# A six-layer transformer block on eight cores: front end on two DMA queues, a home of its own for one stream's expert activations, and a new order of the two streams

## The chip, the cores and the metric

The kernel runs on the 8 cores of one Trainium2 chip. Each core does the same work on its own 4 of the 32 batch rows, and no core talks to another. The time is that of the slowest core, in microseconds (us).

## What is computed

All arithmetic is fp32 unless said. With `x` of 32 x 64 x 128 (so T = 256 tokens on a core, D = 128):

```python
x = x + mamba(layernorm(x))            # in_proj, conv of 3, silu, selective scan over 16 states, gate, out_proj
x = x + xattn0(layernorm(x), ctx, mask)  # 16 heads of 64, keys and values from ctx
x = x + moe0(layernorm(x))             # 8 experts, top 2 of a softmax, silu(gate) * up, width 256
x = x + attn1(layernorm(x))            # 16 heads of 8, rope, causal
x = x + xattn1(layernorm(x), ctx)      # 16 heads of 8, causal
x = x + moe1(layernorm(x))             # 8 experts, top 2, relu, width 512
```

In the scan, `h = exp(delta * a) * h + delta * b * u` and `y = sum(h * c)`, with `delta = softplus(...)`. In both expert layers every expert is computed for every token, and the gate, zero outside the top two, weighs the results.

## The kernel before

The 256 tokens of a core are two streams, 0 and 1, of 128 tokens. `program(t)` lists the steps of stream t: `steps` (the rates and inputs of the scan), eight `scan` steps of two states each with `spread`, `decay`, `copy_c`, `weigh` and `add`, then `gate_y`, `mix`, and for each further layer `stats` and `norm` (layernorm) and its own steps. `norm` transposes the normalised tile on PE, and ACT copies it back as `xT`. The first cross attention is `queries0`, `scores0`, `max0`, `shift0`, `sum0`, `probs`, `values0`, `out0`. `context` makes the keys and values of the last cross attention. An expert layer is, for each expert, `up` (four 128x128 matmuls), `act`, and `down`, whose result DVE adds into `x_res`. The attentions of layers 4 and 5 are `scores1`, `max1`, `probs`, `values1`, `turn_out`, `out1`. `project1` and `rotate` precede the first of them.

Each engine is in order. Which stream's steps it runs next is written out by hand: `TURNS` has for each engine a list of counts, so many steps of stream 0, then so many of stream 1, and so on. Every handover between engines is a wait on a semaphore. `WARM` and the `WARM_` constants put filler matmuls on PE ahead of certain steps. Their results go nowhere.

Each stream has four PSUM banks, `at(t, 0)` to `at(t, 3)`. The weights come in packs, each by one DMA, all on the queue of SP, in the order of need. The queue of ACT carries only `b_dt` and the mask. The front end ahead of the lists is written out: layernorm 1, `in_proj`, the convolution on ACT and DVE, and `fuse_steps`, which multiplies two weight matrices into `w_step` (`w_xd`, `w_dt` of the pack `mamba`, bank 7, copied by DVE at L1153). The identity that PE needs for its transposes comes with the pack `lead`. POOL computes `rstd` (L863), clears `V1` (L903, L906) and in the scan multiplies by c (L882). In the expert layers the activations `hidden` of both streams lie in the tile `swept`, the scan's buffer.

## Time and profile before

| | us |
|---|---|
| three runs | 182.42, 183.8, 184.06 (median 183.8) |
| the profiled execution | 183.57 |
| span of its slowest core, core 3 | 181.8 |
| spans of all cores | 178.6 to 181.8 |
| busy in the span of core 3: PE | 159.1 (88%) |
| DVE | 120.8 (66%) |
| ACT | 71.8 (40%) |
| POOL | 37.4 (21%) |

The profile shows one execution on core 3. Its span runs from the first to the last instruction. The execution's own time is 1.8 us more than the span. A busy PE includes the fillers: 24.0 us of its 159.1 are matmuls of `warm`. The PE clock is given as granted share, 1.00 being 2.4 GHz and 0.50 being 1.2 GHz.

### The profile page before, as it was taken

Reading aid. Unit: us, or ns where it says so; the run is one execution under the profiler, and the core shown is the slowest. Engines: PE = TensorE matmul, PEld = TensorE weight load, DVE = VectorE, ACT = ScalarE, POOL = GpSimd, SP = SyncE. Lnnn points to the kernel's source line nnn. Section 1 sums busy time; section 2 is a strip of 40 time slices with the busy share of each in tenths; the row PEclk is TensorE's granted clock in tenths of the full one; section 3 lists DMA queues with packets and bytes.
Section 4 is the critical chain, followed back from the end, with each engine's and each line's share of the span. In section 5 each row is a group of like instructions: output and inputs, shape, how many; then the busy total and the mean of one; then the engine's idle time right before and its main releaser. Section 6 shows DMA issues by size and latency. Waiting matters only on the chain.

```text
span 181.8 us, 3639 instructions; the slowest of 8 cores (178.6 to 181.8 us)
## 1 busy us (share of the span) xinstructions
PE 159.1 (88%) x1415; PEld 124.8 (69%) x1415; DVE 120.8 (66%) x323; ACT 71.8 (40%) x184; POOL 37.4 (21%) x50
## 2 busy tenths in 40 slices
PE   7698789985899859898999997898788899999994
PEld 2377556673688537577999985445446498998994
DVE  2445799699999653652979999865263592676552
ACT  2165896337868114624223220115322173371120
POOL 1500165251576424061200020200202100100000
PEclk9879975999579999999999999999999999999999
DMA  4899999970000000000000000000000000000000
GB/s 71 254 331 342 350 317 392 321 278 15 0 4 0 0 0 4 4 2 4 0 0 2 4 0 0 4 0 0 4 0 0 5 0 0 5 0 0 4 0 29
DMA packets 2195, 12.47 MB, mean 69 GB/s; under 512 B 377, under 2 KB 1026, under 8 KB 1666
## 3 DMA queue, kind: packets, MB, share of 16 engines
q1 hardware_dynamic: 2032, 12.20, 20.5%
q8 instruction: 11, 0.18, 0.4%
q10 hardware_dynamic: 146, 0.03, 0.1%
q14 instruction: 6, 0.05, 0.1%
HBM read 12.11 MB, written 0.13 MB: 67 GB/s over the span
## 4 chain that ended last, share of the span: by engine, by line
PE 42%; issue 20%; DVE 11%; POOL 3%; ACT 2%; DVEq 0%; POOLq 0%
PE ps L425 40%; DVE swept L948 2%; POOL rstd L863 2%; DVE ps L940 2%; DVE xn L931 1%; PE ps L439 1%; POOL x_res L871 1%; POOL swept L882 1%; DVE scores L1015 1%; DVE row_max L1012 1%; ACT scores L791 1%; ACT probsT L795 1%; DVE stats L924 1%; ACT early L799 1%; PE ps L591 0%
## 5 line engine op out<-in xcount | busy, mean ns | idle before, releaser
L425 PE MATMUL ps<-xT,pack_moe 128*128 128x128 f32 x256 | 33.1, 277 | 0.0
L425 PEld LDWEIGHTS ps<-xT,pack_moe 128*128 128x128 f32 x256 | 30.6, 192 | 0.6 <-issue 0.5
L882 POOL TENSOR_TENSOR swept<-swept,c_copy 128x512 f32<-128x512 f32 x16 | 20.3, 1269 | 32.3 <-DVE swept L948 31.6
L425 PE MATMUL ps<-pack_moe,swept 128*128 128x128 f32 x192 | 26.2, 279 | 0.7 <-DVE x_res L1128 0.6
L425 PE MATMUL ps<-warm 128*128 128x512 bf16 x83 | 24.0, 407 | 1.2 <-DVE warm L1136 1.2
L425 PEld LDWEIGHTS ps<-pack_moe,swept 128*128 128x128 f32 x192 | 23.3, 192 | 1.6 <-issue 1.2
L755 ACT ACTIVATE decay<-late,pack_mamba 128x128 f32<-128x128 f32 x64 | 19.8, 391 | 3.7 <-DVE late L966 3.7
L425 PE MATMUL ps<-swept,pack_lead 128*128 128x256 f32 x64 | 19.8, 456 | 1.4 <-POOL swept L882 1.4
L948 DVE TENSOR_TENSOR_SCAN swept<-decay,ps 128x512 f32<-128x512 f32 x16 | 19.5, 1221 | 2.0 <-ACT decay L755 0.8
L863 POOL TENSOR_TENSOR rstd<-var_eps,half 128x1 f32<-128x1 f32 x12 | 6.6, 549 | 67.2 <-DVE var_eps L926 67.2
L425 PEld LDWEIGHTS ps<-swept,pack_lead 128*128 128x128 f32 x64 | 13.6, 225 | 6.5 <-POOL swept L882 3.6
L1128 DVE SCALAR_TENSOR_TENSOR x_res<-ps,gate,x_res 128x128 f32<-128x128 f32 x32 | 10.9, 348 | 8.3 <-PE ps L425 7.7
L737 ACT COPY xT<-ps 128x128 f32<-128x128 f32 x12 | 3.2, 265 | 29.5 <-PE ps L439 29.5
L425 PEld LDWEIGHTS ps<-warm 128*128 128x128 bf16 x83 | 8.3, 108 | 8.0 <-issue 3.1
L827 ACT ACTIVATE swept<-ps,pack_moe 128x128 f32<-128x128 f32 x32 | 9.0, 382 | 11.1 <-PE ps L425 11.1
L940 DVE TENSOR_TENSOR ps<-late,ps 128x512 f32<-128x512 f32 x16 | 11.1, 692 | 2.2 <-PE ps L425 1.8
L822 ACT ACTIVATE gated<-ps 128x256 f32<-128x256 f32 x16 | 6.0, 382 | 14.8 <-PE ps L425 14.8
L795 ACT COPY probsT<-ps 128x1024 f32<-128x1024 f32 x6 | 6.1, 1010 | 11.5 <-PE ps L591 11.5
L425 PEld LDWEIGHTS ps<-bc_split,sel 96*128 96x128 bf16 x64 | 5.1, 116 | 6.1 <-DVE ps L940 4.7
L439 PE MATMUL ps<-pack_lead,xn 128*128 128x128 f32 x12 | 3.9, 325 | 6.1 <-DVE xn L931 6.0
L425 PE MATMUL ps<-bc_split,sel 96*128 96x128 bf16 x64 | 6.2, 254 | 3.4 <-DVE ps L940 3.4
L1110 DVE TENSOR_SCALAR swept<-ps,pack_moe 128x128 f32<-128x128 f32 x32 | 8.9, 341 | 0.0
(153 smaller groups left out, 234.9 us busy)
## 6 DMA issues: line engine op xcount, KB each, us to landing
pack_moe<-in_moe SPq DMA_DIRECT2D x1, 4120.0 KB, 34.8
pack_moe<-in_moe SPq DMA_DIRECT2D x1, 3076.0 KB, 22.6
pack_attn<-in_attn SPq DMA_DIRECT2D x1, 1088.0 KB, 12.8
pack_keys<-in_keys SPq DMA_DIRECT2D x1, 1024.0 KB, 11.8
pack_mamba<-in_mamba SPq DMA_DIRECT2D x1, 673.0 KB, 7.8
pack_attn<-in_attn SPq DMA_DIRECT2D x1, 514.0 KB, 23.7
pack_attnx<-in_attnx SPq DMA_DIRECT2D x1, 385.0 KB, 13.4
pack_shape<-in_shape SPq DMA_DIRECT2D x1, 326.0 KB, 11.0
```

Source lines behind the costliest of these rows:

```text
L425: return pe.matmul(out_ap, lhsT, rhs, start=start, stop=stop)
L439: pe.transpose(at(t, norm_bank(l), P), xn[:, t, :], ident).then_inc(xnT_done[t], 1)
L755: ins = act.activation(decay[:, s % RING, i, c, :], delta[:, c, cols(t)], ACT.Exp, scale=a_neg[:, c, n:n + 1])
L795: act.copy(probsT[:, t].rearrange("p h q -> p (h q)"), banks(t, probs_bank(k))).then_inc(pT_ready[t], 1)
L822: act.activation(gated[:, t, e % RING, :], at(t, e % RING, C0 * P), ACT.Tanh, scale=0.5).then_inc(tanh_done[t], 1)
L827: ins = act.activation(hidden[:, t, e % RING, c, :], at(t, bank_slot(m, e) % RING)[:, c * P:(c + 1) * P], ACT.Relu, bias=b_1[:, e, c:c + 1])
L863: pool.tensor_tensor(rstd[:, t:t + 1], var_eps[:, t:t + 1], half[:, t:t + 1], ALU.pow).then_inc(rstd_ready[t], 1)
L882: pool.tensor_tensor(weighed[:, s % RING], state[:, s % RING], c_rows, ALU.mult).then_inc(hc_done[t], 1)
L940: dve.tensor_tensor(at(t, 2).rearrange("p (i c t) -> p i c t", i=PAIR, c=NC), du[:, :, cols(t)].unsqueeze(1).to_broadcast([P, PAIR, NC, P] ...
L948: dve.tensor_tensor_scan(state[:, s % RING].rearrange("p i c t -> p (i c t)"), decay[:, s % RING].rearrange("p i c t -> p (i c t)"), at(t, 2),
L1110: ins = dve.tensor_scalar(hidden[:, t, e % RING, c, :], at(t, bank_slot(m, e) % RING)[:, c * P:(c + 1) * P], b_1[:, e, c:c + 1], 0.0, ALU. ...
L1128: dve.scalar_tensor_tensor(x_res[:, t, :], at(t, 3, D), gate[:, t, e:e + 1], x_res[:, t, :], ALU.mult, ALU.add).then_inc(acc_done[t], 1)
```

## The change

**Front end.** The pack `lead` is gone. The identity is a tile of its own, which POOL fills with ones and cuts to the diagonal. `w_conv` and `b_conv` travel with `w_in`. `w_xd` and `w_dt` become the pack `steps`. ACT's queue issues `w_in` and `mamba` ahead of the two small loads, SP's issues `x`, `steps` and then the rest. POOL does all its clearing ahead of the first `rstd`. On PE the bias of stream 0's rates goes in ahead of `fuse_steps`, into bank 0 instead of 3, then come the scan's inputs (`step_inputs`), the rates, and the turned context. On DVE the skip term `y_sum` and the sign of `a_neg` move into `steps_of`, behind the split of b and c. ACT copies `ctxT` after the three steps of softplus.

**Banks.** `spread` writes bank 3 and the sum over states bank 0, the other way round than before. So stream 1's first spread goes to the bank of its rates, and waits for `delta_ready`.

**Home.** `hidden` becomes a list: stream 0's activations lie in the pack `keys0`, which is free by then, stream 1's in `weighed`. A wait on the scan's end is dropped.

**Order.** All four lists of `TURNS` are new.

```diff
 PACKS = {
-    "lead": (("ident", P), ("w_conv", NC * 3), ("b_conv", NC)),
-    "w_in": (("w_in", 2 * DI),),
-    "mamba": (("w_xd", NC * DI), ("w_dt", NC * DI), ("w_xbc", NC * 3 * 2 * N), ("a_log", NC * N), ("d_par", NC), ("k_scan", K_SCAN)),
+    "w_in": (("w_in", 2 * DI), ("w_conv", NC * 3), ("b_conv", NC)),
+    "steps": (("w_xd", NC * DI), ("w_dt", NC * DI)),
+    "mamba": (("w_xbc", NC * 3 * 2 * N), ("a_log", NC * N), ("d_par", NC), ("k_scan", K_SCAN)),
...
 TURNS = {
     "tensor": (
-        1, 2, 1, 3, 4, 1, 1, 1, 1, 1, 1, 1, 4, 1, 1, 3, 1, 1, 1, 3, 1, 8, 5, 1, 1, 1, 3, 3,
+        2, 3, 1, 1, 2, 1, 2, 1, 2, 2, 2, 1, 3, 5, 2, 3, 1, 8, 3, 1, 2, 1, 4, 2, 1, 1, 9, 1,
...
-        hidden = swept.rearrange("p k r i c t -> p (k r i c t)").rearrange("p (t r c i) -> p t r c i", t=NP, r=RING, c=C1)
+        hidden = [x.rearrange("p (r c i) -> p r c i", r=RING, c=C1) for x in
+                  (packs["keys0"][:, 0:RING * C1 * P], weighed.rearrange("p r i c t -> p (r i c t)"))]
...
             sp.dma_start(x_in[:], a["x"]).then_inc(x_loaded, 16)
-            load("lead")
-            load("w_in")
-            load("mamba")
+            load("steps")
...
+            def step_bias(t):
                 for m in range(NC):
+                    mm(ps[:, (0, 7)[t], m * P:(m + 1) * P], b_dt[:, m * P:(m + 1) * P], ones_row, m == 0, False)
+
+            def steps_of(t):
+
+                if t == 0:
+                    pe.wait_ge(loaded["mamba"], 16)
+                    pe.wait_ge(u_ready, NC)
+                    step_inputs(t).then_inc(bc_done[t], 1)
+                    pe.wait_ge(wstep_ready, 1)
+                    step_rates(t).then_inc(z_done[t], 1)
+                    turn_ctx()
...
                 if g == 0 and t == 1:
+                    pe.wait_ge(delta_ready[t], 1)
...
-                    ins = mm(at(t, 0)[:, i * P:(i + 1) * P], sel[:, n:n + 1].to_broadcast([96, P]), bc_split[:, cols(t)])
+                    ins = mm(at(t, 3)[:, i * P:(i + 1) * P], sel[:, n:n + 1].to_broadcast([96, P]), bc_split[:, cols(t)])
...
             in_proj()
+            pe.wait_ge(ones_set, ROW)
+            pe.wait_ge(small_loaded, 32)
+            step_bias(0)
             fuse_steps()
-            turn_ctx()
...
+            act.dma_start(packs["w_in"][:], a["w_in"]).then_inc(loaded["w_in"], 16)
+            act.dma_start(packs["mamba"][:], a["mamba"]).then_inc(loaded["mamba"], 16)
...
-            for t in range(STREAMS):
-                stats_root(t, 0)
+            pool.memset(ident, 1.0).then_inc(ones_set, 1)
+            pool.wait_ge(ones_set, 3)
+            pool.affine_select(ident, ident, [[1, P]], ALU.is_equal, 0.0, base=0, channel_multiplier=-1).then_inc(ones_set, 1)
...
             pool.wait_ge(ones_set, ONES)
+            for t in range(STREAMS):
+                stats_root(t, 0)
...
-                    elif e == 0:
-                        dve.wait_ge((hc_done, y_added)[t][1], STEPS)
```

The order as the engines see it, at three places. First PE in the front end, before: `pack_w_in` is `in_proj`, the x4 of `pack_mamba` is `fuse_steps`, `early` is first the bias `b_dt` and then `w_step`, `u_act,pack_mamba` is the scan's inputs.

```order
L425 MATMUL ps<-xT,pack_w_in 128x256 x4
L425 MATMUL ps<-pack_mamba 128x256 x4
L455 MATMUL ps<-pack_lead,ctx_in 128x128 x2
L425 MATMUL ps<-early 128x128
L425 MATMUL ps<-u_act,early 128x128 x2
L425 MATMUL ps<-early 128x128
L425 MATMUL ps<-u_act,early 128x128 x2
L425 MATMUL ps<-u_act,pack_mamba 96x128 x2
L425 MATMUL ps<-ctxT,pack_keys 128x256 x4
```

The same place now:

```order
L425 MATMUL ps<-xT,pack_w_in 128x256 x4
L425 MATMUL ps<-early 128x128 x2
L425 MATMUL ps<-pack_steps 128x256 x4
L425 MATMUL ps<-u_act,pack_mamba 96x128 x2
L425 MATMUL ps<-u_act,early 128x128 x4
L455 MATMUL ps<-ident,ctx_in 128x128 x2
L425 MATMUL ps<-bc_split,sel 128x128 x8
L425 MATMUL ps<-ctxT,pack_keys 128x256 x6
```

The scan's inputs moved from last to ahead of the rates, the bias ahead of `fuse_steps`, and the first spread ahead of the keys.

Second, PE at the end of the first cross attention, before: `pack_attn,early` is stream 0's `out0`, the two rows of `pack_attnx` are `context`, L591 is stream 1's `probs`, L439 is stream 0's `norm` 2, `probsT,V` is stream 1's `values0`, `xT,pack_moe` is stream 0's first `up`.

```order
L425 MATMUL ps<-pack_attn,early 128x128 x8
L425 MATMUL ps<-ctxT,pack_attnx 128x128
L425 MATMUL ps<-pack_attnx,ctxT 64x64 x4
L591 MATMUL ps<-pack_lead,scores 128x128 x8
L425 MATMUL ps<-warm 128x512 x3
L439 MATMUL ps<-pack_lead,xn 128x128
L425 MATMUL ps<-probsT,V 64x64 x32
L425 MATMUL ps<-xT,pack_moe 128x128 x4
```

The same place now:

```order
L425 MATMUL ps<-pack_attn,early 128x128 x8
L601 MATMUL ps<-ident,scores 128x128 x8
L425 MATMUL ps<-ctxT,pack_attnx 128x128
L425 MATMUL ps<-pack_attnx,ctxT 64x64 x4
L425 MATMUL ps<-probsT,V 64x64 x32
L425 MATMUL ps<-warm 128x512 x3
L439 MATMUL ps<-ident,xn 128x128
L425 MATMUL ps<-xT,pack_moe 128x128 x4
```

Stream 1's `probs` went ahead of stream 0's `context`, and stream 1's `values0` ahead of stream 0's `norm`.

Third, DVE where stream 0 has its first causal attention, before: the rows of `x_res` are stream 1's last `down` of the first expert layer, L924 to L931 its layernorm, L1051 and L1052 stream 0's `max1`, L1034 to L980 stream 1's `rotate`.

```order
L1128 SCALAR_TENSOR_TENSOR x_res<-ps,gate,x_res 128x128
L924 BN_STATS stats<-x_res 128x6
L925 BN_AGGR mean_var<-stats 128x2
L926 TENSOR_SCALAR var_eps<-mean_var 128x1
L931 TENSOR_SCALAR xn<-x_res,mean_var,rstd 128x128
L1051 TENSOR_REDUCE row_max<-ps 128x16
L1052 TENSOR_TENSOR scores<-ps,row_max 128x1024
L1034 SCALAR_TENSOR_TENSOR late<-ps,pack_attn,pack_shape 128x128 x2
L1038 TENSOR_TENSOR kT_0<-late 128x128
L980 TENSOR_TENSOR Kx<-kT_0,pack_shape 128x512
```

Around the same `max1` now (L1073, L1074), where L1119 and L1122 are stream 1's `act` and L1148 its `down`:

```order
L1119 SCALAR_TENSOR_TENSOR gated<-gated,ps 128x256
L1122 TENSOR_TENSOR swept<-gated,ps 128x256
L1148 SCALAR_TENSOR_TENSOR x_res<-ps,gate,x_res 128x128
L1073 TENSOR_REDUCE row_max<-ps 128x16
L1074 TENSOR_TENSOR scores<-ps,row_max 128x1024
L1119 SCALAR_TENSOR_TENSOR gated<-gated,ps 128x256
L1122 TENSOR_TENSOR swept<-gated,ps 128x256
L1148 SCALAR_TENSOR_TENSOR x_res<-ps,gate,x_res 128x128
```

Stream 0's first attention moved from behind stream 1's expert layer into the middle of it. Stream 0's eight experts come nearly alone ahead of it, where the two streams' experts alternated before.

## Rows read from the trace of the kernel before

**Rows 1.** Cores: the span of two cores and their mean granted clock.
```profile
core 0: 179.0 us, clock 0.990
core 3: 181.8 us, clock 0.953
```

**Rows 2.** Stretches, PE alone: stretch, its length, PE busy (count), clock, DMA.
```profile
128.00:150.00 22.00, 18.56 (x194) 1.00 0.01 2
150.00:180.00 30.00, 28.68 (x270) 1.00 0.01 3
```

**Rows 3.** Timeline of the front end, core 3: start, length, what, idle before it.
```profile
4.24 1.09 POOL L863 TENSOR_TENSOR rstd<-var_eps,half 128x1 f32<-128x1 f32 x2 [3.27 <-DVE var_eps L926]
...
5.28 1.09 POOL L903 MEMSET V<- 128x576 f32 x2
...
5.36 1.09 DVE L931 TENSOR_SCALAR xn<-x_in,mean_var,rstd 128x128 f32<-128x128 f32 x1 [0.18 <-POOL rstd L863]
...
7.92 3.64 PE L425 MATMUL ps<-xT,pack_w_in 128*128 128x256 f32 x8 [0.44 <-DMA pack_w_in<-in_w_in]
...
11.39 1.89 PE L425 MATMUL ps<-pack_mamba 128*128 128x256 f32 x8
...
13.32 0.69 DVE L1153 COPY early<-ps 128x512 f32<-128x512 f32 x1 [1.50 <-PE ps L425]
...
14.27 0.45 PE L425 MATMUL ps<-early 1*128 1x128 f32 x2 [0.77 <-DVE early L1153]
...
16.89 0.29 DVE L957 CAST bc_split<-ps 96x128 bf16<-96x128 f32 x1 [1.75 <-PE ps L425]
...
20.76 1.22 DVE L948 TENSOR_TENSOR_SCAN swept<-decay,ps 128x512 f32<-128x512 f32 x1 [0.81 <-ACT decay L755]
```

**Rows 4.** Timeline of stream 1's first scan step: its b product and PE's `gate_y`.
```profile
42.91 0.69 DVE L940 TENSOR_TENSOR ps<-late,ps 128x512 f32<-128x512 f32 x1
...
43.14 0.68 PE L425 MATMUL ps<-pack_shape,y_sum 128*128 128x128 f32 x4 [0.32 <-DVE y_sum L997]
```

**Rows 5.** Timeline from the first cross attention into the first expert layer.
```profile
80.14 1.09 PE L591 MATMUL ps<-pack_lead,scores 128*128 128x128 f32 x8
...
80.39 0.59 DVE L989 TENSOR_TENSOR V<-ps,pack_attnx 64x128 f32<-64x128 f32 x2 [0.49 <-PE ps L425]
...
84.13 1.16 PE L425 MATMUL ps<-xT,pack_moe 128*128 128x128 f32 x8
```

**Rows 6.** Timeline of PE, from the first expert layer to the second.
```profile
104.47 1.06 PE L425 MATMUL ps<-xT,pack_moe 128*128 128x128 f32 x8
...
105.81 1.06 PE L425 MATMUL ps<-xT,pack_moe 128*128 128x128 f32 x8
...
108.64 0.27 PE L439 MATMUL ps<-pack_lead,xn 128*128 128x128 f32 x1
...
115.53 0.33 PE L439 MATMUL ps<-pack_lead,xn 128*128 128x128 f32 x1
...
120.93 0.60 PE L425 MATMUL ps<-turn 128*128 128x256 bf16 x4 [0.42 <-DVE V L989]
...
129.36 0.33 PE L439 MATMUL ps<-pack_lead,xn 128*128 128x128 f32 x1 [1.25 <-DVE xn L931]
...
145.24 1.13 PE L425 MATMUL ps<-xT,pack_moe 128*128 128x128 f32 x8
```

**Rows 7.** Timeline of DVE, stream 1's last experts and stream 0's first attention.
```profile
104.23 0.35 DVE L1128 SCALAR_TENSOR_TENSOR x_res<-ps,gate,x_res 128x128 f32<-128x128 f32 x1
...
105.28 0.34 DVE L1128 SCALAR_TENSOR_TENSOR x_res<-ps,gate,x_res 128x128 f32<-128x128 f32 x1
...
110.08 0.61 DVE L1034 SCALAR_TENSOR_TENSOR late<-ps,pack_attn,pack_shape 128x128 f32<-128x128 f32 x2
...
113.38 0.35 DVE L1128 SCALAR_TENSOR_TENSOR x_res<-ps,gate,x_res 128x128 f32<-128x128 f32 x1
...
115.39 1.22 DVE L1051 TENSOR_REDUCE row_max<-ps 128x16 f32<-128x1024 f32 x1
```

More of the change, by code:

```diff
@@ L220 @@
 WARM_COLUMNS = 512
-WARM_BANK = {"gate_y": 0, "queries0": 2, "scores0": 0, "probs": 2, "values0": 0, "out0": 2, "up": 0, "project1": 0, "scores1": 1, "values1": 2,
+WARM_BANK = {"gate_y": 3, "queries0": 2, "scores0": 0, "probs": 2, "values0": 0, "out0": 2, "up": 0, "project1": 0, "scores1": 1, "values1": 2,
              "turn_out": 3, "out1": 0, "queries_x": 0}
@@ L261, in build @@
                 at += n
[L262 removed]
+        k_scan, kc = w["k_scan"], w["k_shape"]
+        ident = sb("ident", [P, P])[:]
         w_in = w["w_in"]
@@ L458, in fuse_steps @@
             def fuse_steps():
-                pe.wait_ge(loaded["mamba"], 16)
+                pe.wait_ge(loaded["steps"], 16)
                 for m in range(NC):
@@ L463, in fuse_steps, with step_rates, step_inputs @@
                 ins.then_inc(inproj_done, 1)
-            def steps_of(t):
-                if t == 0:
-                    pe.wait_ge(ones_set, ROW)
-                    pe.wait_ge(small_loaded, 32)
-                    pe.wait_ge(wstep_ready, 1)
-                    pe.wait_ge(u_ready, NC)
-                z = ps[:, (3, 7)[t], 0:NC * P]
+            def step_bias(t):
                 for m in range(NC):
-                    mm(z[:, m * P:(m + 1) * P], b_dt[:, m * P:(m + 1) * P], ones_row, True, False)
+                    mm(ps[:, (0, 7)[t], m * P:(m + 1) * P], b_dt[:, m * P:(m + 1) * P], ones_row, m == 0, False)
+            def step_rates(t):
+                for m in range(NC):
                     for c in range(NC):
-                        ins = mm(z[:, m * P:(m + 1) * P], w_step[:, c, m * P:(m + 1) * P], u_act[:, c, cols(t)], False, c == NC - 1)
-                if t == 0:
-                    ins.then_inc(z_done[t], 1)
+                        ins = mm(ps[:, (0, 7)[t], m * P:(m + 1) * P], w_step[:, c, m * P:(m + 1) * P], u_act[:, c, cols(t)], False,
+                                 m == NC - 1 and c == NC - 1)
+                return ins
+            def step_inputs(t):
                 bc = ps[0:96, 2, 0:P] if t == 0 else ps[0:96, 7, 2 * P:3 * P]
@@ L719, in _ @@
             fill(bank(2), WARM_START)
-            pe.wait_ge(loaded["lead"], 16)
+            pe.wait_ge(ones_set, IDENT)
             for t in range(STREAMS):
@@ L762, in steps_of @@
                 e = dt_e[:, :, cols(t)]
-                act.activation(e, ps[:, (3, 7)[t], 0:NC * P].rearrange("p (c t) -> p c t", c=NC), ACT.Abs).then_inc(soft_step[t], 1)
+                act.activation(e, ps[:, (0, 7)[t], 0:NC * P].rearrange("p (c t) -> p c t", c=NC), ACT.Abs).then_inc(soft_step[t], 1)
                 act.wait_ge(soft_step[t], 1)
@@ L767, in steps_of @@
                 act.activation(e, e, ACT.Ln, bias=1.0).then_inc(soft_step[t], 1)
+                if t == 0:
+                    act.wait_ge(inproj_done, 5)
+                    act.copy(ctxT[:], ps[:, 4, 0:T]).then_inc(ctxT_ready, 1)
             def context(t, k):
@@ L826, in up @@
                     for c in range(C1):
-                        ins = act.activation(hidden[:, t, e % RING, c, :], at(t, bank_slot(m, e) % RING)[:, c * P:(c + 1) * P], ACT.Relu,
+                        ins = act.activation(hidden[t][:, e % RING, c, :], at(t, bank_slot(m, e) % RING)[:, c * P:(c + 1) * P], ACT.Relu,
                                              bias=b_1[:, e, c:c + 1])
@@ L840, in _ @@
                 norm(t, 0)
-            act.wait_ge(loaded["lead"], 16)
+            act.wait_ge(loaded["w_in"], 16)
             for c in range(NC):
@@ L851, in _ @@
             act.preload_act_table_set("natural_log_exp_and_others")
-            act.wait_ge(inproj_done, 5)
-            act.copy(ctxT[:], ps[:, 4, 0:T]).then_inc(ctxT_ready, 1)
             act.wait_ge(loaded["mamba"], 16)
@@ L961, in steps_of @@
                 dve.tensor_tensor(bc_split[64:96, c], bc_res[64:96, c], bc_mid[64:96, c], ALU.subtract).then_inc(split_ready[t], 1)
-                z = ps[:, (3, 7)[t], 0:NC * P].rearrange("p (c t) -> p c t", c=NC)
+                if t == 0:
+                    for k in range(NC):
+                        dve.tensor_scalar(y_sum[:, k, :], u_act[:, k, :], d_par[:, k:k + 1], None, ALU.mult)
+                    dve.wait_ge(a_exp_ready, 1)
+                    dve.tensor_scalar(a_neg, a_exp[:], -1.0, None, ALU.mult).then_inc(setup, 1)
+                z = ps[:, (0, 7)[t], 0:NC * P].rearrange("p (c t) -> p c t", c=NC)
                 dve.wait_ge(soft_step[t], 3)
@@ L1141, in _ @@
                 norm(t, 0)
-            dve.wait_ge(loaded["lead"], 16)
+            dve.wait_ge(ones_set, IDENT)
             dve.tensor_copy(ident16[:], ident)
```

37 lines of the change are left out of this document (16 added, 21 removed), and 10 rows, old and new, of the table TURNS.

## The prediction

> **What bounds the kernel now.** I read the view of the cores first. The slowest core's span is 181.8 us at a mean clock of 0.953, another's is 179.0 us at 0.990 [rows 1]: 2.8 us of the time are clock, which this change doesn't touch by design. I work in the times of core 3. Then I read the stretches. From 150 us to the end PE is busy 28.68 of 30 us at clock 1.00, without a filler [rows 2]. That last stage is bound by PE's own work, and only a start of it at an earlier time shortens the kernel. From 128 to 150 us PE is busy 18.56 of 22 us [rows 2], but the timeline shows warm fillers there between almost all of its steps. This is the stage of the two causal attentions, and what bounds it is the round through the engines: scores on PE, maximum and shift on DVE, exponential on ACT, transposes on PE, copy on ACT, and so on. Last I read the timelines for the points at which one stage hands over to the next, since in each of them one engine's fixed order decides. The kernel's length is then a sum of five pieces: front end, first scan, second scan with the first cross attention, the stretch from the first `up` of the first expert layer (84.13) to the first `up` of the second (145.24, so 61.1 us long [rows 5, 6]), and the PE-bound rest.
>
> **Front end: 1.7 us gained.** Before, `in_proj` starts at 7.92, of which the last 0.44 is a wait for `w_in` [rows 3]. The second normalised tile took 1.09 us on DVE beside POOL's clearing of V, which also shows 1.09 for its two pieces [rows 3]. A DVE operation on 128x128 elsewhere takes 0.35 [rows 7]. The clearing now comes ahead of `rstd`, so this tile should be ready 0.7 us earlier, at 5.7. From its end (6.45) to a ready `in_proj` (7.48) there was 1.0 us, so `in_proj` starts near 6.8. The distance to `fuse_steps` was 3.47 us [rows 3], then come two pairs of bias matmuls of 0.45 [rows 3], which now stand ahead of it. `fuse_steps` starts at 11.2 and ends at 13.1, nearly where it ended before: on PE almost nothing is won. The gain is behind it. DVE waited 1.75 us for the scan's inputs until 16.89, since they were PE's last item [rows 3]. Now PE does them while DVE copies `w_step` (0.69 [rows 3]). After the copy and three small operations, which I estimate at 0.6, the split starts at 14.5 instead of 16.89. From its start to the first scan there were 3.87 us [rows 3]. To these is added the skip term, which stood in a gap and now stands on the path: 128x256 twice, as many elements as the copy of 0.69. So the first scan starts at 19.1 instead of 20.76.
>
> Bounds. `in_proj` took 3.64 us for eight passes, where `fuse_steps` took 1.89 for eight of the same shape [rows 3], so it ran at half the clock. An earlier or denser start that keeps the clock gives up to 1.7 us more. On the other side stands POOL. Its idle time of 3.27 us ends at 4.24 with `rstd` [rows 3]. Into it must go the fill of the identity, the diagonal cut, whose price no row shows, the 1.09 of the two large clearings and four small ones. I bound the cut from below by nothing and from above by the whole idle time, 3.27; in the second case `rstd` comes about 2 us late and the front end gains nothing or loses 0.3. I take a cut that fits, since the nearest thing in size, a POOL row of 128x576 clearing, is 0.55 each [rows 3].
>
> **Scans: 1.1 us lost.** The first scan's inner pace is set by DVE and doesn't change: the four copies of V are only placed one step later. At stream 1's first step something is lost. Its spread now goes to the bank of the rates, so it waits for `delta_ready`, and it stands behind `gate_y` on PE. Before, DVE's product with b started at 42.91, before PE's `gate_y` (43.14, 0.68 long [rows 4]). Now the product waits for `gate_y` and a spread of about that length: 43.1 + 0.7 + 0.6 = 44.3 or 1.4 us later. `mix` then no longer stands between two scan steps, which gives back 0.3. Behind the waiting product are queued all eight scan steps of stream 1 on DVE, and behind them POOL's and PE's parts. At the end of the scans the kernel is 0.6 us ahead.
>
> **Into the expert layer: 1.0 us lost, nothing won.** Before, `context` was done ahead of stream 1's `probs` (80.14), and DVE added its result at 80.39 [rows 5]. Stream 0's statistics stand behind this addition on DVE. Now `probs` of stream 1 go first. They wait for POOL, at 80.14 - 0.6 = 79.5, take about 0.95, and `context` with its handover another 1.0: the addition is at 81.4, so 0.6 us ahead has become 1.0 behind. From the addition to the first `up` there were 3.74 us [rows 5], which included `values0` of stream 1. This is now done ahead of it, which I estimate to save 0.6. First `up` at 84.5, against 84.13, which makes 1.0 lost in this piece: after the whole first half the kernel is 0.4 us behind. I choose this over the simpler sum of front end gains, since the fixed order eats them here.
>
> **Expert layer and attentions: 58.3 instead of 61.1 us.** Three parts.
> First, stream 0's experts almost alone. One `up` and one `down` take 1.34 us on PE (104.47 to 105.81), and the same on DVE 1.05 (104.23 to 105.28) [rows 6, 7], so PE sets the pace: 8 x 1.34 = 10.7. With stream 1's `out0`, `context`, `norm`, routing and first `up` in between (I estimate 3.9), 14.6. From a stream's last addition (113.38 [rows 7]) to its transposed tile (115.53 [rows 6]) there were 2.15, and in between stand stream 1's routing and its first `act`, 0.8: 17.5 us, where before stream 0's `norm` 3 came 24.5 after (108.64 [rows 6]).
> Second, stream 1's experts with stream 0's first attention inside. Here DVE sets the pace: 1.4 us from the transposed tile to its rotation (108.64 to 110.08), 3.0 for the rotations (110.08 to 113.38 less an addition [rows 7]), 8 x 1.05 less the first `act`, so 7.6, the maximum and shift of twice 1.22 [rows 7], 0.6 for the division, 2.15 for the layernorm, and 1 us for PE, which waits behind the maximum: 18.2. Stream 1's `norm` 3 then comes at 84.5 + 17.5 + 18.2 = 120.2, 4.7 us later than before (115.53 [rows 6]).
> Third, from there to the second expert layer. Before, 29.7 us (115.53 to 145.24 [rows 6]). Of these, 5.4 passed until stream 1's scores (120.93), then 8.4 in which stream 0's first attention ran its second half, and 15.9 from stream 0's `norm` 4 (129.36) [rows 6]. The 8.4 now shrink to the scores themselves, 1.2: 5.4 + 1.2 + 15.9 = 22.5 us.
> Together 58.2, taken as 58.3, a gain of 2.8. What is late next is stream 1: its own first attention starts 4.7 us later and still has to hide.
>
> **Rest: nothing.** PE-bound before [rows 2] and with the same matmuls. The home of its own for stream 0's activations costs nothing and gives nothing: the dropped wait was for a scan that ended 20 us before, and the same operations read and write the new tiles.
>
> **Sum.** -1.7 + 1.1 + 1.0 - 2.8 + 0.0 = -2.4. The profiled execution, 183.57 us with a span of 181.8, becomes 181.2. It lies 0.2 below the median of the runs, 183.8, so the forecast is **181.4 us**.
>
> **Rivals.**
> *Stream 1 doesn't hide* (slower). Stream 1's chain is late by 4.7 us at its `norm` 3. If from there its attention and stream 0's second one get in each other's way on DVE and ACT as the two do now, the stretch stays at 29.7 instead of 22.5, and the time is 188.6. The point from which it decides is 24.9: beyond that the kernel is slower than before. For it speaks that both maxima stand in a row on DVE and that PE waited 1.25 us for DVE at 129.36 [rows 6]. Against it, that stream 0 comes into this stretch a whole half attention further on. A milder form, half of the 7.2, gives 185.0.
> *The front end doesn't come* (no change). POOL's diagonal is slow, or the first tile lands late because two queues now share the engines. The gain of 1.7 is then gone and the time is 183.1; with 1 us of loss 184. For it speaks that all of layernorm 1 now hangs behind seven POOL instructions. Against it, that most of the gain comes from the order behind `fuse_steps`. The Trainium skill has a rule that speaks against this part of the change: DMA: Bandwidth & Descriptors, Rules for kernel authors, says that spreading DMAs over the issuing engines brings no bandwidth, as all run on the same 16 engines and interleave. By that rule `w_in` could come earlier only at the cost of `x`, and the front end would gain the missing `lead` alone; the trace's wait of 0.44 for `w_in` is all that a second queue can win, and my sum doesn't need more.
> *More than forecast*. The expert stretch runs without my allowances (57.3), `in_proj` keeps its clock, and core 3's dips, the 2.8 between rows 1, fall elsewhere or away: 177 to 179.5.
>
> **How the numbers follow.** Forecast and its neighbourhood, 179.5 to 182: 0.45. More: 0.15. Front end lost or the attention stretch a bit longer, 182 to 184: 0.24. Milder form of the first rival, 184 to 185.6: 0.06. The slower rival, above 185.6: 0.10. A measurement of this kernel can tell about 1% from no change, so 182.0 to 185.6 is the same. Faster 0.60, same 0.29, slower 0.11. The range from 178.2 to 184.4 leaves out 0.05 below and 0.13 above.
>
> **What would show it.** In the changed profile: the first scan near 19.1 (18 to 20); stream 1's first b product behind PE's `gate_y`; the first `up` of the first expert layer within 1 us of 84.1; stream 0's `norm` 3 near 102 and stream 1's near 120; the first `up` of the second expert layer near 142.8; from there 34.6 us to the end of the last matmul group, as before. The forecast is wrong if `rstd` of the first layernorm comes after 5 us, if stream 1's scores drag so that the last stretch begins after 145, or if a clock of 0.5 shows up in the attentions, where there was none.

## Result: 189.3 us, 3.3% slower, and the profile after

The changed kernel takes 189.3 us (median of four runs, 188.56 to 190.19), the kernel before beside it 183.3. The ratio is 1.033, with a 95% interval of 1.026 to 1.041. I had forecast 181.4 us and faster. Executions in which the cores of one die ran at a lower clock, or that took over 1.5% more than the fastest of their kernel, are left out of the times here. Each ratio is against runs of the kernel before taken beside it, since its own median moved between 183.3 and 184.5 us from chip to chip.

The profiled execution took 188.81 us. The view of the cores answers to [rows 1]: every core is slower than 184 us, so this is no single core's mishap.

```profile
core 0: 187.0 us, clock 0.973
core 1: 184.1 us, clock 0.981
...
core 6: 185.3 us, clock 0.972
core 7: 184.9 us, clock 0.972
```

The two late stretches of PE answer to [rows 2] (stretch, length, PE busy with count, granted clock, DMA). Each holds 0.6 us more of PE's work than before, and no lower clock. The kernel is behind, so the two windows now hold other work than in [rows 2]. The last stage is as it was: from 150.48 us to the end of the span there are 36.5 us, and in [rows 1, 6] 36.6.

```profile
128.00:150.00 22.00, 19.13 (x202) 1.00 0.00 1
150.00:180.00 30.00, 29.30 (x276) 1.00 0.01 2
```

**Front end.** This timeline of core 0 (start, length, engine, what, and in brackets the idle time before it and what ended it) answers to [rows 3].

```profile
0.82 0.39 ACTq L852 DMA_DIRECT2D pack_w_in<-in_w_in  x1
...
1.24 0.29 POOL L916 TENSOR_SCALAR_AFFINE_SELECT ident<-ident 128x128 f32<-128x128 f32 x1
1.24 0.46 ACTq L853 DMA_DIRECT2D pack_mamba<-in_mamba  x1
...
2.29 0.35 ACTq L855 DMA_DIRECT2D mask_in<-in_mask  x1
...
4.90 0.29 DVE L941 BATCH_NORM_STATS2 stats<-x_in 128x6 f32<-128x128 f32 x1 [3.71 <-DMA x_in<-in_x]
...
5.75 1.08 POOL L878 TENSOR_TENSOR rstd<-var_eps,half 128x1 f32<-128x1 f32 x2 [2.36 <-DVE var_eps L943]
...
8.82 2.49 PE L425 MATMUL ps<-xT,pack_w_in 128*128 128x256 f32 x8
...
15.16 0.29 DVE L1165 TENSOR_SCALAR bias<-mask_in 128x256 bf16<-128x256 uint8 x1 [7.81 <-DMA mask_in<-in_mask]
...
15.27 1.19 PE L425 MATMUL ps<-early 1*128 1x128 f32 x4 [3.96 <-DMA mask_in<-in_mask]
...
16.39 3.78 PE L425 MATMUL ps<-pack_steps 128*128 128x256 f32 x8
...
20.21 0.69 DVE L1173 COPY early<-ps 128x512 f32<-128x512 f32 x1 [2.82 <-PE ps L425]
...
21.33 0.28 DVE L974 CAST bc_split<-ps 96x128 bf16<-96x128 f32 x1
...
25.89 1.22 DVE L965 TENSOR_TENSOR_SCAN swept<-decay,ps 128x512 f32<-128x512 f32 x1 [0.81 <-ACT decay L767]
```

The reader is to see three things. The diagonal cut on POOL cost 0.29 us, and POOL waited for DVE, not DVE for POOL. `x` came late. And both DVE and PE stand still for the mask, the last load on ACT's queue, issued at 2.29 and there at 15.1. On DVE the whole convolution stands behind that wait, on PE the bias products and `fuse_steps`. On the other seven cores DVE reads the mask at 12.9 to 13.4; in the kernel before it read it at 6.2 to 7.4.

The stretches of PE on core 0 show a second price.

```profile
9.00:11.30 2.30, 2.30 (x9) 1.00 0.98 301
11.30:15.20 3.90, 0.01 (x1) 0.77 0.94 204
15.20:20.20 5.00, 4.93 (x14) 0.50 1.06 335
```

PE is idle for 3.9 us, and behind that its granted clock is 0.50, that is 1.2 GHz. So `fuse_steps` takes 3.78 us, on all eight cores 3.39 to 3.78, where it took 1.89 [rows 3].

**Scans and cross attention.** Answers to [rows 4], then to [rows 5].

```profile
47.15 0.68 PE L425 MATMUL ps<-pack_shape,y_sum 128*128 128x128 f32 x4 [0.77 <-DVE y_sum L1019]
...
47.67 0.61 PE L425 MATMUL ps<-bc_split,sel 96*128 96x128 bf16 x8
...
48.20 0.70 DVE L957 TENSOR_TENSOR ps<-late,ps 128x512 f32<-128x512 f32 x1
```

```profile
84.91 1.09 PE L601 MATMUL ps<-ident,scores 128*128 128x128 f32 x8 [0.57 <-POOL scores L902]
...
86.82 0.59 DVE L1011 TENSOR_TENSOR V<-ps,pack_attnx 64x128 f32<-64x128 f32 x2 [2.16 <-PE ps L425]
...
90.17 1.13 PE L425 MATMUL ps<-xT,pack_moe 128*128 128x128 f32 x8 [0.40 <-issue]
```

From the first scan to the first `up` there are 64.28 us. In the kernel before there were 63.37 on core 3 [rows 3, 5] and 61.74 to 61.76 on six other cores. The b product comes 22.31 us after the first scan here and came 22.15 after it on core 3, but 20.6 on cores 0 and 4 of the kernel before. Core 3's granted clock was 0.83 from 20 to 40 us, core 0's was 1.00. So the loss in this piece shows only against cores with the higher clock.

**Expert layer and attentions.** Answers to [rows 6], and one row to [rows 7].

```profile
108.25 0.33 PE L439 MATMUL ps<-ident,xn 128*128 128x128 f32 x1 [0.50 <-DVE xn L948]
...
128.00 0.33 PE L439 MATMUL ps<-ident,xn 128*128 128x128 f32 x1
...
150.48 1.13 PE L425 MATMUL ps<-xT,pack_moe 128*128 128x128 f32 x8
```

```profile
125.22 0.26 DVE L1080 RECIPROCAL row_sum<-ps 128x16 f32<-128x16 f32 x1 [1.26 <-PE ps L425]
...
125.85 0.35 DVE L1148 SCALAR_TENSOR_TENSOR x_res<-ps,gate,x_res 128x128 f32<-128x128 f32 x1
```

From `up` to `up` there are 60.31 us, and 60.30 to 60.32 on every core; before 61.1.

**Where the 7.6 us between my forecast span (179.4) and this one (187.0) lie:** front end +6.8 (first scan 25.89 against 19.1), from there to the first `up` -1.1 (64.3 against 65.4), expert stretch +2.0 (60.3 against 58.3), rest -0.1.

Medians over the eight cores of each profile, which leave out what is peculiar to cores 3 and 0, show a smaller front end loss: the first scan is 3.7 us later (23.9 against 20.2), the stretch to the first `up` 2.5 us longer (64.3 against 61.8), the stretch from `up` to `up` 0.8 shorter.

### The profile page after: what moved, and what is told of

Same layout as the page of the kernel before. It is cut to its first block, busy times and chain, and to the rows that moved or that the text cites. A ratio compares the mean times of both kernels' runs of the same rounds, so it can differ in the third digit from the quotient of the medians.

```text
span 187.0 us, 3629 instructions; the slowest of 8 cores (184.1 to 187.0 us)
## 1 busy us (share of the span) xinstructions
PE 156.2 (84%) x1404; PEld 122.9 (66%) x1415; DVE 120.7 (65%) x323; ACT 71.6 (38%) x184; POOL 37.8 (20%) x52
## 4 chain that ended last, share of the span: by engine, by line
PE 38%; DVE 13%; issue 11%; ACT 4%; POOL 3%; DVEq 0%; POOLq 0%
PE ps L425 35%; DVE swept L965 3%; ACT probsT L810 2%; PE ps L601 2%; DVE ps L957 2%; DVE late L1056 1%; PE ps L439 1%; POOL scores L902 1%; DVE x_res L1148 1%; DVE xn L948 1%; POOL rstd L878 1%; DVE Kx L1002 1%; POOL swept L897 1%; DVE row_max L1034 1%; DVE scores L1037 1%
## 5 line engine op out<-in xcount | busy, mean ns | idle before, releaser
L425 PE MATMUL ps<-warm 128*128 128x512 bf16 x72 | 22.1, 421 | 2.1 <-DVE warm L1156 1.2
L425 PE MATMUL ps<-swept,ident 128*128 128x256 f32 x64 | 17.6, 414 | 1.4 <-POOL swept L897 1.4
L1148 DVE SCALAR_TENSOR_TENSOR x_res<-ps,gate,x_res 128x128 f32<-128x128 f32 x32 | 11.1, 348 | 8.4 <-PE ps L425 7.7
L425 PEld LDWEIGHTS ps<-swept,ident 128*128 128x128 f32 x64 | 12.2, 204 | 5.7 <-POOL swept L897 3.9
L425 PE MATMUL ps<-pack_moe,swept 128*128 128x128 f32 x96 | 13.9, 281 | 1.8 <-DVE x_res L1148 1.7
L425 PE MATMUL ps<-pack_moe,pack_keys 128*128 128x128 f32 x96 | 13.7, 279 | 0.4 <-DVE x_res L1148 0.4
L425 PEld LDWEIGHTS ps<-pack_moe,swept 128*128 128x128 f32 x96 | 12.0, 191 | 2.8 <-DVE swept L1122 2.3
L425 PEld LDWEIGHTS ps<-pack_moe,pack_keys 128*128 128x128 f32 x96 | 12.0, 192 | 0.7 <-issue 0.5
L425 PE MATMUL ps<-bc_split,sel 96*128 96x128 bf16 x64 | 5.4, 231 | 5.8 <-DVE ps L957 5.3
L425 PEld LDWEIGHTS ps<-bc_split,sel 96*128 96x128 bf16 x64 | 4.2, 103 | 8.1 <-DVE ps L957 7.0
L806 ACT ACTIVATE scores<-scores 128x1024 f32<-128x1024 f32 x6 | 6.3, 1055 | 7.9 <-DVE scores L1037 4.0
```

Source lines behind the costliest of these rows:

```text
L425: return pe.matmul(out_ap, lhsT, rhs, start=start, stop=stop)
L806: act.activation(scores[:, t, :], scores[:, t, :], ACT.Exp).then_inc(exp_done[t], 1)
L1148: dve.scalar_tensor_tensor(x_res[:, t, :], at(t, 3, D), gate[:, t, e:e + 1], x_res[:, t, :], ALU.mult, ALU.add).then_inc(acc_done[t], 1)
```

## The experiments

**My theory:** the loads' place on the queues costs it all. The mask stands behind 421 KB on ACT's queue, and two queues side by side bring `x` late. **Rival:** the new order costs it. Two groups of runs test this, each summed up in a table behind it. The runs were made on several chips, so the ratios are the better comparison. "First scan" gives the range over the cores of the profiled execution.

### Which load, on which queue

**small_first.** The changed kernel, the small loads ahead of the packs on ACT's queue.

```diff
-            act.dma_start(packs["w_in"][:], a["w_in"]).then_inc(loaded["w_in"], 16)
-            act.dma_start(packs["mamba"][:], a["mamba"]).then_inc(loaded["mamba"], 16)
             act.dma_start(b_dt, a["b_dt"]).then_inc(small_loaded, 16)
             act.dma_start(mask_in[:], a["mask"].partition_broadcast(P)).then_inc(small_loaded, 16)
+            act.dma_start(packs["w_in"][:], a["w_in"]).then_inc(loaded["w_in"], 16)
+            act.dma_start(packs["mamba"][:], a["mamba"]).then_inc(loaded["mamba"], 16)
```

> The changed kernel with one edit: ACT's queue issues b_dt and the mask ahead of the two packs w_in and mamba, not behind them. Theory A (the mask's late landing, at 13 to 15 us instead of 6 to 7, holds the bias matmuls on PE and the convolution on DVE for 3 to 4 us): the first scan starts 3.5 to 5 us earlier and the time falls from 189.3 to about 185. Theory B (the new order of the streams, or the second queue's delay of x, is what costs): the mask's wait vanishes but the time stays above 187.5.

Measured 187.2 us, ratio 1.018 (1.012 to 1.024), only 2.1 less than the change, where I had expected 185 us. The mask is early, and now `w_in` is late. Timeline of core 4:

```profile
8.70 0.29 DVE L1165 TENSOR_SCALAR bias<-mask_in 128x256 bf16<-128x256 uint8 x1 [3.44 <-DMA mask_in<-in_mask]
...
9.58 3.78 PE L425 MATMUL ps<-xT,pack_w_in 128*128 128x256 f32 x8 [3.38 <-DMA pack_w_in<-in_w_in]
```

So part of the wait only changed its name: with `b_dt` and the mask ahead of it on ACT's queue, `w_in` holds `in_proj` back to 8.6 to 9.8 us on all cores, 7.2 to 8.8 in the change. `in_proj` then takes 2.9 to 3.8 us, and `fuse_steps` 3.7 to 3.8 on five of the eight cores.

**mask_late_use.** Loads as in the change (only `b_dt` goes first), but nobody ahead of the convolution waits for the mask.

```diff
+            act.dma_start(b_dt, a["b_dt"]).then_inc(loaded["w_in"], 16)
             act.dma_start(packs["w_in"][:], a["w_in"]).then_inc(loaded["w_in"], 16)
...
-            pe.wait_ge(small_loaded, 32)
...
             link(dve.tensor_copy(causal16[:], k_scan[:, K_CAUSAL:K_SEL]))
+            dve.wait_ge(small_loaded, 16)
+            link(dve.tensor_scalar(bias0[:], mask_in[:], -NEG, NEG, ALU.mult, ALU.add))
```

> The changed kernel with every load on the queue that the change gives it, but TensorE no longer waits for the mask ahead of the convolution's first product (b_dt goes first on ScalarE's queue and shares w_in's semaphore; VectorE's reading of the mask stands behind the copy of w_step). So the mask may land as late as it did and nobody ahead of the first scan waits for it. If that wait is what costs, the first product of the convolution comes at 10.5 to 12.5 us instead of 15.3, and the first scan at 21.5 to 23 instead of 25.9: 184 to 186 us. If late x and in_proj are the larger part, the gain is under 2 us: 187.5 to 189.

Measured 183.8 us over three runs (183.5 to 185.6), ratio 1.011 (1.002 to 1.021), where the change has 1.033: 4.0 us less by the ratios, 5.5 by the medians. The mask is still read as late, at 13.0 to 15.5. `x` is read earlier than in the change, with `w_in` issued 0.5 us later, but `in_proj` starts no sooner (6.8 to 8.6), so the gain isn't that. On core 5 DVE still waits for it, but behind its copy of `w_step`:

```profile
11.91 0.69 DVE L1170 COPY early<-ps 128x512 f32<-128x512 f32 x1 [1.29 <-PE ps L425]
...
14.83 0.29 DVE L1175 TENSOR_SCALAR bias<-mask_in 128x256 bf16<-128x256 uint8 x1 [2.04 <-DMA mask_in<-in_mask]
```

The first scan comes earlier than I expected, at 18.0 to 20.5 us, and `fuse_steps` takes 1.99 us on all eight cores. The matmuls stand where the change has them, so their place was not what halved the clock. What has gone is the idle time ahead of them.

The edit did not free the first scan of the mask altogether. DVE's reading of it stands ahead of the split of b and c, and on five cores DVE waits there (0.16 to 2.04 us). The first scan comes 5.0 us behind that reading on every core, so on these five the mask still holds it up. PE uses the mask for the first time in stream 0's `scores0`, near 55 us.

**small_on_sp.** The packs stay on ACT's queue, `b_dt` and the mask go to SP's.

```diff
             sp.dma_start(x_in[:], a["x"]).then_inc(x_loaded, 16)
+            sp.dma_start(b_dt, a["b_dt"]).then_inc(small_loaded, 16)
+            sp.dma_start(mask_in[:], a["mask"].partition_broadcast(P)).then_inc(small_loaded, 16)
             load("steps")
```

> The changed kernel with only the two small loads (b_dt and the mask) moved from the end of ScalarE's queue to SyncE's, right behind x; w_in and the mamba pack keep ScalarE's queue. If the small loads' place behind 421 KB is what costs, the mask lands at 7 to 9 us instead of 12.9 to 15.2 and the convolution starts 5 us earlier, less what in_proj then still holds back: 182 to 184 us, ratio 0.99 to 1.00 against the kernel before. If two queues side by side are the fault whatever they carry (x and w_in each late), x still lands at 3.7 to 4.8 us and in_proj starts at 8.5 to 9.5 us, as in the run with the small loads first on ScalarE's queue: 185.5 to 187.5 us. If the new order is the fault, 187 us or more.

Measured 182.6 us, ratio 0.995 (0.992 to 0.999): 6.7 less than the change, from two lines. `x` is still late on half of the cores. On core 5, DVE reads it at 4.78 and `in_proj` (7.99, 3.58 long) runs at half the clock; on core 0, with `x` read at 3.71, `in_proj` starts at 6.90 and takes 1.93. Late `x` doesn't always cost the clock: core 2 reads it at 4.28, and its `in_proj` takes 1.93 as well.

**sp_queue, sp_queue_again.** The changed kernel with all large loads on SP's queue; ACT's carries only the small ones.

```diff
             sp.dma_start(x_in[:], a["x"]).then_inc(x_loaded, 16)
+            load("w_in")
             load("steps")
+            load("mamba")
...
-            act.dma_start(packs["w_in"][:], a["w_in"]).then_inc(loaded["w_in"], 16)
-            act.dma_start(packs["mamba"][:], a["mamba"]).then_inc(loaded["mamba"], 16)
```

> The changed kernel with w_in and mamba back on SP's queue (order x, w_in, steps, mamba, ctx and so on), so that ACT's queue carries b_dt and the mask alone, as before. Everything else of the change stays. Theory A, with x landing 0.8 to 2 us late under the two queues as a second part: x lands near 3.3 again, the mask near 7, and the time is 182 to 184, at or below the kernel before (183.3). Theory B: 186 or more, since the order is as in the changed kernel.

> The same kernel as sp_queue (181.9 us over three undisturbed runs), for a profile and more times beside the run above. If the changed kernel's loss lies in the place of its loads alone, 181.4 to 182.2 us again, where my forecast for the changed kernel was 181.4; above 183 us the earlier value was chance.

Measured 181.95 us (three runs, ratio 0.986, 0.980 to 0.992) and 181.1 (six runs, ratio 0.984, 0.978 to 0.990), each at or just below the range expected. The rest of the change is kept, so this is what it is worth without its placing of loads. Timeline of core 0 of the second:

```profile
3.48 0.29 DVE L941 BATCH_NORM_STATS2 stats<-x_in 128x6 f32<-128x128 f32 x1 [2.29 <-DMA x_in<-in_x]
...
7.06 1.99 PE L427 MATMUL ps<-xT,pack_w_in 128*128 128x256 f32 x8 [0.23 <-DMA pack_w_in<-in_w_in]
...
7.19 0.29 DVE L1165 TENSOR_SCALAR bias<-mask_in 128x256 bf16<-128x256 uint8 x1 [1.26 <-DMA mask_in<-in_mask]
...
9.62 1.99 PE L427 MATMUL ps<-pack_steps 128*128 128x256 f32 x8
...
17.34 1.22 DVE L965 TENSOR_TENSOR_SCAN swept<-decay,ps 128x512 f32<-128x512 f32 x1 [0.81 <-ACT decay L769]
```

**before_two_queues.** The other way round: the kernel before, with its packs put where the change has them.

```diff
             load("lead")
-            load("w_in")
-            load("mamba")
...
+            act.dma_start(packs["w_in"][:], a["w_in"]).then_inc(loaded["w_in"], 16)
+            act.dma_start(packs["mamba"][:], a["mamba"]).then_inc(loaded["mamba"], 16)
             act.dma_start(b_dt, a["b_dt"]).then_inc(small_loaded, 16)
```

> The kernel before with one edit: its w_in and mamba packs are issued on ScalarE's queue ahead of b_dt and the mask, as the change issues them. Packs, order and memsets are those of the kernel before, so the mamba pack is here 673 KB and the mask stands behind 935 KB instead of 421. In the kernel before, VectorE reads the mask ahead of the convolution's sums (at 6.2 to 7.4 us; the sums start about 9 us). If the place of the small loads behind the packs is the cause, the mask lands at 13 us or later, the sums wait 4 to 8 us for it, and the time is 188 to 193 us. If the loss needs the change's new order of the front end, the time is under 185.5 us.

Measured 189.2 us, ratio 1.029 (1.018 to 1.040). This one edit makes of the kernel before what the whole change made of it. (The two packs are 256 and 673 KB, so 929 together and not 935.) Timeline of core 2, whose span was the longest:

```profile
4.02 0.29 DVE L924 BATCH_NORM_STATS2 stats<-x_in 128x6 f32<-128x128 f32 x1 [2.87 <-DMA x_in<-in_x]
...
14.92 0.29 DVE L1145 TENSOR_SCALAR bias<-mask_in 128x256 bf16<-128x256 uint8 x1 [7.78 <-DMA mask_in<-in_mask]
...
27.92 1.22 DVE L948 TENSOR_TENSOR_SCAN swept<-decay,ps 128x512 f32<-128x512 f32 x1 [0.94 <-ACT decay L753]
```

| kernel | `x` read | mask read | first scan | us | ratio |
|---|---|---|---|---|---|
| before | 2.8 to 3.4 | 6.2 to 7.4 | 19.3 to 21.2 | 183.3 | 1 |
| after | 3.7 to 4.9 | 12.9 to 15.2 | 23.0 to 25.9 | 189.3 | 1.033 |
| small_first | 2.8 to 3.8 | 7.3 to 8.7 | 20.5 to 24.0 | 187.2 | 1.018 |
| mask_late_use | 2.9 to 3.8 | 13.0 to 15.5 | 18.0 to 20.5 | 183.8 | 1.011 |
| small_on_sp | 3.7 to 4.8 | 6.3 to 7.9 | 17.1 to 19.9 | 182.6 | 0.995 |
| sp_queue_again | 3.1 to 3.6 | 6.8 to 7.7 | 16.8 to 17.8 | 181.1 | 0.984 |
| before_two_queues | 3.9 to 4.5 | 12.5 to 14.9 | 22.3 to 27.9 | 189.2 | 1.029 |

The theory holds. The ratio falls by 0.049 from the change to sp_queue_again. Of that, 0.038 go with the small loads' place on the queue, 0.022 of them with the wait for the mask ahead of the convolution alone, and the last 0.011 with the packs on a second queue. The traces say the same: both later stretches are alike in the change and in sp_queue_again (64.3 and 60.3 us), and the median first scan moves by 6.5 us (23.9 to 17.4), as much as the median span of the cores (185.1 to 178.6).

### The order of the streams

**before_new_order, sp_queue_old_order.** `TURNS` of the change in the kernel before, and `TURNS` of the kernel before in sp_queue.

> The kernel before with the four new lists of turns and nothing else of the change. If the new order is worth what the prediction's sum gave it without the front end (+1.1 +1.0 -2.8, though with the old banks the spread needn't wait for delta_ready): 182 to 184. If the new order is the cause of the loss: 187 or more.

> As sp_queue (changed kernel, w_in and mamba on SP's queue), but with the old lists of turns. Against sp_queue it gives the worth of the new order on the new front end. From the traces of before and after: the stretch from the first to the second expert layer took 60.3 us against 61.1, so I expect the two orders within 1.5 us of each other: 182 to 184. If the order were the cause of the loss, this would be 4 us or more faster than sp_queue.

Measured 184.6 us, ratio 1.005 (1.001 to 1.009), and 182.3 and 183.4 (two runs). The rival is out as the cause of the loss. The new order costs 0.5% on the old front end, where I had expected 182 to 184 us. On the new one the kernel with it was 0.3 to 1.5 us faster, on too few runs to be more than a hint. The traces are clearer, and show that order and front end need each other. All with the loads in their old place, the second expert layer's first `up` comes at 143.1 us in the kernel before (median of the cores), at 143.2 with the new front end alone, at 145.0 with the new order alone, and at 142.0 with both. With the old lists PE does the keys ahead of stream 0's first spread, and DVE's first b product waits for that spread, 1.54 us on six cores and 3.9 on two. On the old front end its stretch from the first scan to the first `up` grew by 2.7 us (61.75 to 64.4), and the next one shrank by 0.8 (61.1 to 60.3). I had priced the first as 1.1 for stream 1's spread and 1.0 for `context`. Three further kernels take these apart, all with the loads of sp_queue.

**sp_context.** On PE, stream 0's `context` goes ahead of stream 1's `probs`. **sp_context_spread.** Also, on PE stream 1's first `spread` goes ahead of stream 0's `gate_y`, and on DVE its first `scan` ahead of `mix`. In steps of PE's order:

```diff
+s1 spread 0
 s0 gate_y
-s1 spread 0
...
+s0 context 0
+s0 context 1
 s1 probs 0
-s0 context 0
-s0 context 1
```

> All large loads on SyncE's queue (as in the run named sp_queue, 181.9 us), and in TensorE's order stream 0's context products of heads 0 and 1 go ahead of stream 1's probs transposes, where the kernel before had them. My forecast priced the new place at 1.0 us on the way into the expert layer. If right: the expert layer's first up comes about 1 us earlier after the first scan, and the time is 180.5 to 181.3 us. If the wait is only passed on (stream 1's residual is then late by as much), 181.5 to 182.5 us, no change.

> As sp_context, and stream 1's first spread goes back ahead of stream 0's gate_y on TensorE, with its first scan ahead of stream 0's mix on VectorE. My forecast priced that place at 1.1 us over the scans. If right, first scan to first up is another 1 us shorter: 179.5 to 180.5 us. If the scans' end is set by VectorE's own work and not by that one wait, no change against sp_context: 180.5 to 182 us.

`context` on PE moved nothing: 64.28 us to the first `up` on four of cores 2 to 7, as before it (the time, 180.75 us, is of one run and tells little). The spread brought 0.89 (63.38 or 63.39 on five cores). Its time, 180.9 us over three runs with a ratio of 0.989 (0.980 to 0.999), doesn't show the gain, and lies above the 179.5 to 180.5 expected. The trace of sp_context_spread, core 2, shows why the first did nothing. POOL, then DVE:

```profile
77.65 1.04 POOL L901 TENSOR_TENSOR Kx<-kT,pack_shape 128x512 f32<-128x512 f32 x1 [2.60 <-ACT kT L780]
78.65 0.55 POOL L869 TENSOR_TENSOR rstd<-var_eps,half 128x1 f32<-128x1 f32 x1
```

```profile
79.23 0.34 DVE L939 TENSOR_SCALAR xn<-x_res,mean_var,rstd 128x128 f32<-128x128 f32 x1 [2.56 <-POOL rstd L869]
```

The layernorm's `rstd` stands on POOL behind `context`'s product, and that waits for ACT's key copy. ACT had the same swap in its own list, and I had read only PE's.

**sp_context_act.** The same swap on ACT too. **sp_norm_first.** Also, on PE stream 0's `norm` 2 ahead of stream 1's `values0`.

```diff
 ACT
+s0 context 0
+s0 context 1
 s1 probs 0
-s0 context 0
-s0 context 1
...
 PE
+s0 norm 2
 s1 values0
-s0 norm 2
```

> As sp_context_spread, and on ScalarE too stream 0's key copies of the first cross attention (its context 0 and 1) go ahead of the copy of stream 1's transposed probabilities. My forecast had priced the new place of context by TensorE's order alone, and putting back TensorE's order alone moved nothing: from the first scan to the first up it stayed 64.28 us. In that run POOL's 128x512 product of the keys waits 2.60 us for ScalarE's key copy, the reciprocal root of the layernorm stands behind it on POOL, and VectorE waits 2.56 us for that. If ScalarE's order is the cause, first scan to first up falls from 63.39 to about 62.2 us and the time is 0.9 to 1.2 us below sp_context_spread's: 179.5 to 180.2 us. If VectorE's values addition or TensorE's transposes are next in line at once, it stays within 0.3 us of 63.39 and the time does not move.

> As sp_context_act (180.6 us), and on TensorE stream 0's transposes of the layernorm (norm 2) go ahead of stream 1's values product. There the normalised tile was ready at 78.66 us and TensorE transposed it at 80.03, behind the values product (78.27) and its warm fillers. If that place is the next link, first scan to first up falls from 62.7 to 62.95 us to about 61.5 and the time to 179.0 to 179.8 us. If stream 1, whose values then come 0.5 to 1 us later, sets what follows, the stretch from up to up grows from 60.3 by as much and the time stays at 180.2 to 181 us.

With ACT's swap the wait for `rstd` is 0.66 instead of 2.56, but the first `up` comes only 0.45 to 0.65 earlier (62.73 to 62.95 on four cores): `norm` stood next behind stream 1's `values0` and its fillers. With that one moved too, it is 62.11 to 62.32 on five cores. Times 180.6 us, ratio 0.981 (0.975 to 0.986), and 179.6 us over five runs, ratio 0.981 (0.972 to 0.989). Both expectations named the right link and asked too much of it: 0.45 to 0.65 and 0.6 us came, where 1.2 each were expected. The last has the shortest times of these runs. Its lead over sp_queue_again, 0.984 against 0.981 in ratios with overlapping intervals, is shown by the traces and not by the times.

| kernel | first scan to `up` | `up` to `up` | us | ratio |
|---|---|---|---|---|
| before | 61.7 to 63.4 | 61.1 | 183.3 | 1 |
| before_new_order | 64.3 to 64.5 | 60.3 | 184.6 | 1.005 |
| sp_queue_old_order | 62.2 to 63.4 | 61.1 | 182.3, 183.4 | |
| sp_queue_again | 64.3 to 64.4 | 60.3 | 181.1 | 0.984 |
| sp_context (cores 2 to 7) | 64.3 to 64.5 | 60.3 | 180.8 | |
| sp_context_spread | 63.4 to 64.5 | 60.3 | 180.9 | 0.989 |
| sp_context_act | 62.7 to 64.0 | 60.3 | 180.6 | 0.981 |
| sp_norm_first | 62.1 to 63.4 | 60.3 | 179.6 | 0.981 |

## Why the prediction was wrong, step by step

**Front end, -1.7 forecast: this step failed.** It came to +5.1 on the profiled cores (first scan 25.89 against 20.76), and to +3.7 between the medians of the cores. I costed the order of the matmuls and POOL's clearing, and asked of the second queue only whether `w_in` would come sooner. I did not follow the two small loads that the change puts behind `w_in` and `mamba` on the same queue, though the change's text says so, and did not ask who waits for them. The mask had no term and no rival.

My rival for this part, "the front end doesn't come", named late `x` by two queues and bounded the loss at 1 us, that is 184 us. The mechanism is there (`x` read at 4.90 instead of 3.39, `rstd` at 5.75, past the 5 us that I had set as a sign), but with the small loads in a good place it leaves 182.6 us. So it was not what made the kernel slower. The Trainium skill's rule, which I had cited from DMA: Bandwidth & Descriptors, Rules for kernel authors, is that spreading loads over the issuing engines doesn't help, as they run on the same 16 DMA engines. The runs agree: with the packs on a second queue and the small loads early, `in_proj` starts at 6.9 to 8.3 (small_on_sp), with the packs back on SP's queue at 6.3 to 7.5, and the kernel gains 1.5 us more. The Trainium skill says on the same page, section Queues, rings and completion order, that each of these engines takes turns between the queues that have work. The trace agrees for `x`, read on core 0 at 4.90 with `w_in` issued beside it on the other queue and at 3.48 with none there but the small loads.

The rest of this term held where it could be seen. In sp_queue_again the first scan comes at 16.8 to 17.8 us, where I had said 19.1, with 1.7 more if `in_proj` kept its clock; it did (1.89 to 1.99 on all cores). From the split to the first scan I had 4.6 us, and the change's trace has 4.56. POOL's cut, bounded by 0 and 3.27, took 0.29.

**Scans, +1.1: the size holds.** Putting the spread back gave 0.89 at the first `up`, and brought the b product itself 1.26 us nearer to the first scan (21.04 against 22.30, core 2), where I had put 1.4. The b product of stream 1 stands behind `gate_y` and its spread, as said.

**Into the expert layer, +1.0: right sum, wrong engine.** Both terms together, 2.1, against 2.5 on like cores. But PE's order alone was worth 0.00. The chain runs over ACT's key copy and POOL's product to `rstd`, 0.45 to 0.65, and over `norm` behind `values0`, 0.6.

**Expert layer and attentions, 58.3: 60.3 came.** The three parts were 17.5, 18.2 and 22.5, and came to 18.1, 19.75 and 22.5. The third is right: stream 1 hides, and the slower rival (29.7 there) did not happen. The first is too small by 0.6, which stays unexplained. The second is too small by 1.5, and most of that is a misread pace on DVE:

```profile
112.78 0.42 DVE L1119 SCALAR_TENSOR_TENSOR gated<-gated,ps 128x256 f32<-128x256 f32 x1
...
117.74 1.21 DVE L1073 TENSOR_REDUCE row_max<-ps 128x16 f32<-128x1024 f32 x1
...
120.13 0.41 DVE L1119 SCALAR_TENSOR_TENSOR gated<-gated,ps 128x256 f32<-128x256 f32 x1
...
123.61 0.35 DVE L1148 SCALAR_TENSOR_TENSOR x_res<-ps,gate,x_res 128x128 f32<-128x128 f32 x1
```

Stream 1's experts take DVE 8.8 us here, 112.78 to 117.74 and 120.13 to 123.96, and I had put 7.6. That is about 1.25 us for each of seven. My 1.05 came from one interval between two additions (104.23 to 105.28 [rows 7]). On the same core of the kernel before, the additions behind it come at 106.28, 107.59 and 108.84, the last two 1.31 and 1.25 us after the one ahead, so the slower pace was there to be read. DVE also waits 1.26 us for PE ahead of the division (125.22), where I had allowed 1.

**Rest, 0:** 36.5 against 36.6 us.

Without the loads' place, the number would have held, and by luck: sp_queue and sp_queue_again gave 182.0 and 181.1 us, but with a first scan 1.3 to 2.3 us earlier and an expert stretch 2.0 us worse than forecast, two errors that cancel. That doesn't rescue the forecast; the change as made contained the loads. It is chance too that the time of my slower rival, 188.6 us, lies near the measured 189.3. Its mechanism, a stretch of 29.7 us, did not happen.

## What to carry to other kernels

When a change moves a large load to another queue, list everything that is issued on that queue behind it, the smallest loads too, and for each who waits for it and what stands behind that wait. A list of the order has to be read for all engines between two steps: a swap put back on PE alone gave nothing, while ACT kept its own. And put the wait for a load as late as it can go in each engine's order: moving it behind the convolution was worth 4 us or more with the load as late as ever, and there it still stood ahead of the first scan.
